# Rotation groups: GpSimd's gathers and the searches run one group further ahead, and ScalarE scales the one-hot rows of B

**Trace summary.** How to read it: one execution, slowest core, us unless ns; L and a number is a source line. 1 busy time by engine, 2 the same in 40 slices (tenths; PEclk the granted TensorE clock), 3 DMA queues, 4 the chain that set the end, 5 groups by cost and what they waited for, 6 DMA issues and landing times.

```text
span 1168.5 us, 26373 instructions
## 1 busy us (share of the span) xinstructions
PE 987.0 (84%) x6320; PEld 834.4 (71%) x6321; DVE 759.9 (65%) x2641; ACT 572.3 (49%) x1610; POOL 616.1 (53%) x1040
## 2 busy tenths in 40 slices
PE   0789967999999999999987609888889989999996
PEld 0466647778888888888755409878879877777785
DVE  3574575888888888888757744344345456666664
ACT  2366623555555555555527625444455534444442
POOL 5940435666666666666505643656642244545543
PEclk9899987999999999999999859999999989999998
DMA  8203103621000000002215442333322122222221
GB/s 245 49 1 91 60 12 87 195 81 28 15 15 15 21 22 15 15 15 21 22 54 165 146 143 92 122 105 106 104 85 67 57 76 89 90 84 85 90 87 56
DMA packets 64262, 85.60 MB, mean 73 GB/s; under 512 B 17687, under 2 KB 52404, under 8 KB 63982
## 3 DMA queue, kind: packets, MB, share of 16 engines
q1 hardware_dynamic: 44645, 43.16, 13.1%
q0 software_dynamic: 18624, 40.41, 11.8%
q10 hardware_dynamic: 966, 1.74, 0.5%
HBM read 53.76 MB, written 33.01 MB: 74 GB/s over the span
## 4 chain that ended last, share of the span: by engine, by line
PE 42%; DVE 18%; issue 16%; POOL 9%; DVEq 6%; ACT 4%; DMA 3%; SPq 1%; another core or an unknown queue 0%; POOLq 0%; ACTq 0%
PE banks L1760 9%; PE banks L1770 9%; DVEq L1367 5%; PE banks L1604 5%; PE banks L1550 3%; PE banks L1478 3%; PE banks L1540 3%; PE banks L1594 3%; POOL R L536 2%; DVE R L1404 2%; DVE R L1412 2%; PE banks L1497 2%; DVE R L1054 2%; DMA R<-in_x_dram 1%; PE banks L1712 1%
## 5 line engine op out<-in xcount | busy, mean ns | idle before, releaser
L1760 PE MATMUL banks<-R 128*128 128x128 f32 x1696 | 213.6, 280 | 11.0 <-issue 8.6
L1770 PE MATMUL banks<-R 128*128 x848 | 202.9, 382 | 17.2 <-ACT R L877 17.2
L1760 PEld LDWEIGHTS banks<-R 128*128 128x128 f32 x1696 | 201.5, 195 | 16.4 <-issue 13.8
L877 ACT ACTIVATE R<-banks,b1c 128x128 f32<-128x128 f32 x424 | 131.0, 369 | 126.1 <-PE banks L1760 102.9
L1770 PEld LDWEIGHTS banks<-R 128*128 128x128 f32 x848 | 153.9, 191 | 36.9 <-issue 20.2
L867 ACT ACTIVATE R<-banks,bet_c,gam_c 128x128 f32<-128x128 f32 x212 | 85.6, 455 | 122.8 <-PE banks L1751 76.5
L615 POOL DMA_INDIRECT send_d<-R,slot_all x98 | 96.5, 984 | 79.2 <-issue 60.8
L1390 DVE COPY R<-R 128x1024 f32 x106 | 76.5, 722 | 82.6 <-issue 72.0
L1604 PE MATMUL banks<-R 128*128 128x128 f32 x768 | 107.5, 283 | 16.6 <-DVE R L1093 8.7
L628 POOL DMA_INDIRECT first_d<-R,dest_now x54 | 60.9, 1127 | 115.0 <-DVE R L1396 107.1
L1604 PEld LDWEIGHTS banks<-R 128*128 128x128 f32 x768 | 95.6, 191 | 34.1 <-DVE R L1093 19.7
(11 more groups left out here) (319 smaller groups left out, 1792.6 us busy)
## 6 DMA issues: line engine op xcount, KB each, us to landing
R<-send_d SPq DMA_DIRECT2D x106, 131.0 KB
R<-in_L_ffn_W_dram SPq DMA_DIRECT2D x16, 512.0 KB
R<-in_x_dram SPq DMA_DIRECT2D x6, 1024.0 KB, 14.7
R<-in_x_dram SPq DMA_DIRECT2D x12, 512.0 KB
rec_d<-R SPq DMA_DIRECT2D x1, 3125.0 KB
send_d<-zrow SPq DMA_DIRECT2D x14, 131.0 KB
send_d<-R,slot_all POOLq DMA_INDIRECT x98
R<-incl_d,R POOLq DMA_INDIRECT x76
```

What stands on the lines that cost most here:

```text
L877: last = nc.scalar.activation(hT[b][:, c, :], bank[2 + 2 * b + c // 2][:, (c % 2) * P:(c % 2 + 1) * P], ACT.Gelu, bias=b1c[:, bass.ds(e, 1 ...
L1760: last = mm(bank[2 + 2 * b + c // 2][:, (c % 2) * P:(c % 2 + 1) * P], w1c[b][:, kb, c * P:(c + 1) * P], xmT[b][:, kb * P:(kb + 1) * P], st ...
L1770: last = mm(bank[6 + b][:, 0:D], hT[b][:, c, :], w2s[:, bass.ds(e, 1), c, :].rearrange("p a h -> p (a h)"), start=(c == 0), stop=(c == H / ...
```

**Old kernel.**

| what | value |
|---|---|
| median of three executions | 1169.66 us |
| profiled execution, its own time / its span | 1170.39 us / 1168.5 us |
| PE busy | 987.0 us (84%) |
| DVE busy | 759.9 us (65%) |
| ACT busy | 572.3 us (49%) |
| POOL busy | 616.1 us (53%) |
| the rotation loop | 16 passes, from 191.2 us to 580.4 us |
| one pass, 391 to 415 us (24.0 us): PE, DVE, ACT, POOL busy | 22.25, 20.97, 13.45, 15.99 us |

**Task.**

```python
def step(mat, t):
    i, j, theta = t
    c, s = jnp.cos(theta), jnp.sin(theta)
    ri, rj = mat[i], mat[j]
    mat = mat.at[i].set(c * ri - s * rj)
    mat = mat.at[j].set(s * ri + c * rj)     # an index past the end writes nothing
    return (mat, None)
mat, _ = jax.lax.scan(step, jnp.eye(256), (src, dst, edge_weight))   # xn @ mat.T
...
x = x + _L0_gnn_ref(xn, edge_weight, src, dst) + _L0_mix_ref(xn[None], ...)[0]
x = x + _L0_ffn_ref(_layernorm(x)[None], ...)[0]     # 8 experts, top 2
```

**Patch.** The fields that POOL computes go into `ahead_fld`, a place of their own, and DVE copies them to `fld` at the start of a pass. POOL's loop and ACT's searches are each one group further ahead, with one more round of them in the prologue. ACT scales the one-hot rows (`scaled`) and DVE only adds them (`rows_read`). DVE and PE have a new order.

```diff
+        ahead_fld = chunk(6, G)
+        Ot = chunk(G, D, dt=BF16)
...
@@ SyncE, ahead of the loads of the expert weights
-            sp.wait_ge(S["recs_in"], 2 * 16 * G)
-            sp.wait_ge(S["rows_in"], 3 * 16 * G)
+            sp.wait_ge(S["recs_in"], 3 * 16 * G)
+            sp.wait_ge(S["rows_in"], 4 * 16 * G)
...
@@ GpSimd
                 pool.wait_ge(S["recs_in"], k * (16 * G) + 16 * G)
-                at_least(pool, S["swapped"], k)
+                at_least(pool, S["taken"], k)
+                at_least(pool, S["TB_psum"], k)
...
             gather_steps(1)
             gather_blocks(2)
             pool.sem_inc(S["B_ready"], 1)
+            fields(1)
+            gather_steps(2)
+            gather_blocks(3)
             with pool.Fori(0, n) as k:
-                fields(k + 1)
-                gather_steps(k + 2)
-                gather_blocks(k + 3)
+                fields(k + 2)
+                gather_steps(k + 3)
+                gather_blocks(k + 4)
...
@@ ScalarE
+            def scaled(k, which, gs):
+
+                act.wait_ge(S["Ot_ready" if which else "Rt_ready"], k + 1)
+                if which == 0:
+                    act.wait_ge(S["GT_psum"], k * 2 + 2)
+                else:
+                    act.wait_ge(S["B_ready"], k + 1)
+                into, ones_, by = ((Bmat, Rt, c_cs), (Both, Ot, c_co))[which]
+                for g in gs:
+                    last = nc.scalar.activation(into[:, g, :], ones_[:, g, :], ACT.Copy, scale=by[:, g:g + 1])
+                last.then_inc(S["scaled_rows"], 1)
...
             search_in(1, range(G))
             search(2, range(G))
+            search_in(2, range(G))
+            search(3, range(G))
             act.sem_inc(S["Y_done"], 2)
...
             with act.Fori(0, n) as k:
                 moved_GT(k)
-                search_in(k + 2, (0, 1))
+                search(k + 4, (0, 1))
                 better(k, 0)
                 apply_v(k, 0)
-                search_in(k + 2, (2, 3))
+                search(k + 4, (2, 3))
+                scaled(k, 0, (0, 1))
                 better(k, 1)
-                search(k + 3, (0, 1))
+                search_in(k + 3, (0, 1))
                 apply_v(k, 1)
+                scaled(k, 0, (2, 3))
                 better(k, 2)
-                search(k + 3, (2, 3))
+                search_in(k + 3, (2, 3))
                 apply_v(k, 2)
+                scaled(k, 1, (0, 1))
                 better(k, 3)
+                scaled(k, 1, (2, 3))
                 apply_v(k, 3)
...
@@ VectorE
+            def take_fields(k):
+
+                dve.wait_ge(S["flds_ready"], k + 1)
+                nc.vector.tensor_copy(fld[:, 0:6, :].rearrange("p a g -> p (a g)"), ahead_fld.rearrange("p a g -> p (a g)"))\
+                    .then_inc(S["taken"], 1)
+                dve.wait_ge(S["taken"], k + 1)
...
             def other_rows(k):
                 for g in range(G):
-                    last = TS(Both[:, g, :], col0[:, :], c_o[:, g:g + 1], c_co[:, g:g + 1], ALU.is_equal, ALU.mult)
-                last.then_inc(S["B_own"], 1)
+                    last = TS(Ot[:, g, :], col0b, c_o[:, g:g + 1], None, ALU.is_equal)
+                last.then_inc(S["Ot_ready"], 1)
...
             def rows_read(k):
 
-                dve.wait_ge(S["B_own"], k + 1)
-                dve.wait_ge(S["Rt_ready"], k + 1)
-                dve.wait_ge(S["GT_psum"], k * 2 + 2)
-                for g in range(G):
-                    last = STT(Bmat[:, g, :], Rt[:, g, :], c_cs[:, g:g + 1], Both[:, g, :], ALU.mult, ALU.add)
-                last.then_inc(S["B_ready"], 1)
+                dve.wait_ge(S["scaled_rows"], k * 4 + 4)
+                TT(Bmat[:, :, :], Bmat[:, :, :], Both[:, :, :], ALU.add).then_inc(S["B_ready"], 1)
...
                 swap(k)
+                take_fields(k1)
+                slot_masks(k1)
                 factor(k, 0)
                 targets_rows(k)
                 other_rows(k)
+                find_hits(k1, (0, 1))
                 factor(k, 1)
                 apply_m(k, 0)
-                rows_read(k)
+                find_hits(k1, (2, 3))
                 factor(k, 2)
-                slot_masks(k1)
-                find_hits(k1, (0, 1))
+                find_latest(k1)
                 apply_m(k, 1)
-                find_hits(k1, (2, 3))
                 factor(k, 3)
-                find_latest(k1)
+                mark_latest(k1)
                 apply_m(k, 2)
-                mark_latest(k1)
                 factor(k, 4)
                 other_part(k1)
+                rows_read(k)
                 apply_m(k, 3)
                 factor(k, 5)
                 build_L(k1)
...
@@ TensorE
                 residual(k, 0)
+                spread_targets(k + 1)
                 better(k, 0)
                 apply_v(k, 0)
                 residual(k, 1)
                 apply_m(k, 0)
                 better(k, 1)
-                spread_targets(k + 1)
                 residual(k, 2)
```

More of the change, by code:

```diff
@@ L278, in gnn_layer @@
                   "mix_psum mix_acc LT_psum o1_psum W_done o2_psum Y_done V_psum V_done M_psum M_done "
-                  "blk_seen rows_in pos_seen recs_in sought_next found_own flds_own flds_ready TB_psum marks_ready Lready B_own B_ready GT_psum GT_done Rt_ready ST_ready Y_ready D_psum D_done "
+                  "blk_seen rows_in pos_seen recs_in sought_next found_own flds_own flds_ready taken Ot_ready scaled_rows TB_psum marks_ready Lready B_own B_ready GT_psum GT_done Rt_ready ST_ready Y_ready D_psum D_done "
                   "incl_out ends_out rec_out rstd_ready stats_own setup_dve ngroups combT_ok comb_pe comb_dve parts_own setup_own wrg_ok x2_psum x2_done "
@@ L310, in bcast_row @@
             return ap.rearrange("(a n) -> a n", a=1).broadcast_to([P, n])
-        sub, v1, v2, v3, lim, isj, sg, twin, dj, tgt, oth, cs, co, csb, cob, single, lastw = [fld[:, i, :] for i in range(17)]
+        tgt, oth, cs, co, lim, single, csb, cob, lastw, sub, v1, v2, v3, isj, sg, twin, dj = [fld[:, i, :] for i in range(17)]
+        a_tgt, a_oth, a_cs, a_co, a_lim, a_single = [ahead_fld[:, i, :] for i in range(6)]
         posA, posB = pos[:, 0, :], pos[:, 1, :]
@@ L568, in fields @@
                 TSp(v3, slotnum[:, :], total[:, :], None, ALU.is_lt)
-                TSp(lim, sub, -1.0, prow[:, :], ALU.mult, ALU.add)
+                TSp(a_lim, sub, -1.0, prow[:, :], ALU.mult, ALU.add)
                 level(2, TTp(isj, sub, r_g, ALU.add))
@@ L575, in fields @@
                 TTp(v1, v1, v3, ALU.mult)
-                TTp(oth, r_j, dj, ALU.subtract)
+                TTp(a_oth, r_j, dj, ALU.subtract)
                 TTp(sg, r_s, sg, ALU.mult)
                 TTp(twin, twin, r_e, ALU.subtract)
[L579 to L584, removed]
+                level(4, TTp(a_tgt, dj, r_i, ALU.add))
+                TSp(a_single, twin, 1.0, None, ALU.add)
+                TTp(a_cs, r_c, v1, ALU.mult)
+                TTp(a_co, sg, v1, ALU.mult)
+                level(5, TSp(a_tgt, a_tgt, -NOROW, None, ALU.add))
+                level(6, TTp(a_tgt, a_tgt, v1, ALU.mult))
                 TSp(slotnum[:, :], slotnum[:, :], float(CAP * G), None, ALU.add)
-                level(7, TSp(tgt, tgt, NOROW, None, ALU.add))
-                nc.gpsimd.tensor_copy(tb16, tgt).then_inc(S["flds_ready"], 1)
+                level(7, TSp(a_tgt, a_tgt, NOROW, None, ALU.add))
+                nc.gpsimd.tensor_copy(tb16, a_tgt).then_inc(S["flds_ready"], 1)
             pool.wait_ge(S["ngroups"], 1)
@@ L1030, in done @@
                 dve.wait_ge(S["dve"], k * PER + (base2 + i))
+            def take_fields(k):
[3 more added lines that the diff above has]
+                dve.wait_ge(S["taken"], k + 1)
             def slot_masks(k):
-                dve.wait_ge(S["flds_ready"], k + 1)
                 for g in range(G):
@@ L1139, in _ @@
             dve.wait_ge(S["xn_ready"], NG12 + 1)
+            take_fields(0)
             slot_masks(0)
@@ L1236, in _ @@
                 apply_m(n, g)
-            dve.wait_ge(S["recs_in"], n * (16 * G) + 2 * 16 * G)
-            dve.wait_ge(S["rows_in"], n * (16 * G) + 3 * 16 * G)
+            dve.wait_ge(S["recs_in"], n * (16 * G) + 3 * 16 * G)
+            dve.wait_ge(S["rows_in"], n * (16 * G) + 4 * 16 * G)
+            dve.wait_ge(S["flds_ready"], n + 2)
             dve.wait_ge(S["Y_ready"], n + 1)
```

**Effect.** The kernel now needs 0.74% more time.

The changed kernel takes 1177.43 us (median of 9 runs, 1175.71 to 1181.13) against 1169.5 us before (10 runs): a ratio of 1.0074, 95% interval 1.0059 to 1.0089. By the ratio it is slower by 8.7 us, by the medians alone by 7.9 us.

The account below looks back on a forecast made before the run. PE was taken as nearly the bound in the loop, 22.3 us busy in a pass of 23.9. Terms -11 - 3 + 5 + 7 + 1.5 came to nearly nothing: 1169 us, range 1160 to 1178.

Parts of the forecast that it names:

- a loop faster by 14 us: In the 16 passes: 0.7 us a pass net, 11 us, and another 3 us from first passes not waiting for fields.
- a start slower by about 13.5: Prologue and first pass: 5 us before PE's first `transform`, 7 us at `search_in(3)`, 1.5 us for slow landings.
- A start of added work: Prologue's added round: first `transform` starts near 196 instead of 191.2, 5 us lost; ACT's `search_in(3)` ahead of `apply_v`, 7 us more.
- slow landings: At the start, gathered blocks landing slowly among the weight loads may cost another 1 or 2 us; 1.5 in the sum.
- PE's gaps behind `factor` and the fields: In the loop, two waits of `better` for DVE's `factor`, 0.95 us a pass, and one for POOL's fields, 0.2, all removed.
- What the new order gives back: In each pass, ACT's scaling and DVE's crowded end take back part of the closed gaps, leaving 0.7 us a pass net.
- The two returns that were named: ACT scaling two rows before `better(k, 1)` holds PE 0.3 to 0.4 us; `rows_read`, about 1.2 us, pushes `factor(k, 5)` and `build_L`.
- First passes that no longer wait for fields: The loop's first passes, which lost more than the others, no longer wait for POOL's fields: another 3 us gained.

**Why the prediction was right or wrong.**

The prediction was of no change, 1169 us (1160 to 1178): a loop faster by 14 us, against a start slower by about 13.5. The kernel takes 1177.43 us, 0.74% or 8.7 us more than before. The main cause of the slowdown is the start, which cost 8.3 us by the trace: when ScalarE's searches of the prologue were moved 15 us forward and nothing else, 7.0 us of the 8.7 came back (ratio 1.0014 instead of 1.0074). A cost of the start was forecast, and a larger one; what failed is the gain that was to pay for it. The loop gained nothing: passes 1 to 15 took 363.86 us against 362.16, 1.7 us more. (8.3 and 1.7 us are read from one execution each; they add up to 10.0 us, a little more than the 8.7 us between the times.)

**A start of added work (predicted 12 us, and 1.5 more for slow landings): right in kind, too large, one link wrong.** The first `transform` was to wait 5 us until both added searches of ScalarE were over. It waited 2.4 us more than before (5.3 against 2.9 us): the signal that stands behind them in ScalarE's program, a `sem_inc`, went out at 190.83 us, while the first of them was running, and PE began at once, though the second search ran until 194.4:

```profile
189.74 0.46 ACT L722 ACTIVATE R<-R,sought_in 128x200 f32<-128x200 f32 x1 [13.92 <-DMA R<-incl_d,R]
...
190.83 3.78 PE L1611 MATMUL banks<-R 128*128 128x128 f32 x16 [5.30 <-ACTq L827]
...
194.22 0.19 ACT L713 ACTIVATION_READ_ACCUMULATOR R<-R,sought 128x1 f32 x1
```

Then the first pass was to stall 7 us because the search in the blocks of group 3 would meet them before they landed. It stalled 6.4 us, but one step earlier, in `search(4)`, which needs the group counter that GpSimd advances only in the last part of its added round. The kernel after:

```profile
202.24 0.23 POOL L537 TENSOR_SCALAR sought<-sought 128x4 f32<-128x4 f32 x1 [0.19 <-POOL R L534]
202.50 0.71 ACT L713 ACTIVATE R<-R,sought 128x500 bf16<-128x500 f32 x1 [7.13 <-POOL sought L537]
...
204.32 2.08 PE L1624 MATMUL banks<-R 128*128 128x128 f32 x8 [6.42 <-ACT R L802]
```

What a halt of PE costs beyond itself is in the last line: eight matmuls took 2.08 us, about 1.1 elsewhere. Table of stretches of the same kernel (us; busy and instructions of PE, PEld, DVE, ACT, POOL; PE's granted clock; DMA share, GB/s):

```profile
197.90:204.30 6.40, 0.00 (x0) 0.00 (x0) 1.03 (x4) 1.80 (x6) 4.44 (x10) 0.82 0.03 2
204.30:209.40 5.10, 5.06 (x20) 4.50 (x20) 2.59 (x8) 3.07 (x9) 4.17 (x9) 0.56 0.48 77
```

After 6.4 us without a matmul the granted clock was 0.56 for 5.1 us, near the lower of its two levels, 1.2 GHz, and 1.00 after that. The Trainium skill says the same (TensorE: Matmul & The Clock Gate, Part 1): an idle array is set to half rate and goes back only after a time at work. In all pass 0 took 33.01 us, 5.9 more than before, and with the 2.4 us of waiting the start cost 8.3 us. (In the two traces the first `transform` starts at about the same time, 190.83 and 191.18 us, because PE happened to be ready 2.7 us earlier in the changed one; a variant of the changed kernel had PE ready as late as before.)

**PE's gaps behind `factor` and the fields (predicted: 1.1 us a pass, all three closed): right.** The waits of `better` for VectorE fell from 8.7 to 2.4 us in nine passes, and the wait for the fields is gone. The 2.4 us are a new wait, ahead of the last `better` of a pass, 0.3 us each time.

**What the new order gives back (predicted 0.4 us a pass, for 0.7 net): the step that failed.** The two returns that were named are there and are small: `residual(k, 2)` waits 0.25 us for ScalarE, which now scales two rows first, and the crowded end of VectorE's pass costs PE the 0.3 us ahead of `better(k, 5)`. They do leave the 0.7 us: the one pass of the changed kernel in which `better(k, 0)` was copied on time took 23.23 us against 23.96, although the next level's copies were 0.6 us late in it. What the sum put at nothing is a third return, of some 1.0 us a pass. In all other passes after the first `residual(k, 1)` waited, some 1.1 to 1.2 us, for ScalarE's copies of `better(k, 0)`, and ScalarE for PE: in the pass begun at 394.37 us the copies started 2.0 and 3.5 us after `better` had, not 0.75 and 1.2. The prediction looked at whether each engine had time for its list; it did not ask what would run beside each handoff once GpSimd's gathers of blocks were shifted by nearly 8 us against the others (from 6.7 us ahead of a `transform` to 1.0 us behind it). With GpSimd's gathers of blocks held back by a chain of five small operations between the first and the second, those copies were on time and six passes in a row took 23.5 to 23.7 us instead of 24.3, which bears this cause out; with all four gathers later the delay met the next level's results instead and the common pass took 23.9 us; with PE's four short matmuls moved behind `better(k, 0)` it met their result and the second copy. The kernels with the gathers moved still took 1.0028 and 1.0049 of the time before, as other passes grew to 25 and 28 us. In the kernel before it met `better(k, 5)`:

```profile
361.21 1.14 PE L1604 MATMUL banks<-R 128*128 128x128 f32 x8
...
361.33 0.95 POOL L536 DMA_INDIRECT R<-incl_d,R  x1 [0.30 <-issue]
...
363.06 0.66 ACT L795 ACTIVATE R<-banks 128x256 f32<-128x256 f32 x2 [1.14 <-PE banks L1604]
```

There it cost little, 0.2 us a pass ahead of `transform`, because PE had L to transpose at that time. This could have been read ahead: a copy 1.85 us after `better` started, where the others of the same pass took 0.75.

**First passes that no longer wait for fields (predicted -3 us): about a third.** The two passes after the first took 49.11 us against 49.52 before; what they take above two common passes fell from 1.6 to 0.6 us. The slower ones late in the loop (24.35 and 24.68 us before) are gone, worth 1.1 us, and the one short pass gives another 1.0. The common pass is 0.3 us longer, 4.8 us in 15. Together that leaves the 1.7 us of loss.

**Open.** By what means GpSimd's gathers delay PE's results was not found. The trace gives PE's semaphore as what ended ScalarE's idleness, so ScalarE was not the late one; but the ends of matmuls are modelled in it, and whether PE finished late or its signal came late is not shown. The delay meets VectorE as well as ScalarE, it meets some results and not others near a gather (with two GpSimd memsets of 128x1024 as the pause, both copies of `better(k, 0)` were on time beside three gathers, the second while the last one ran), and in the kernel with the small pause it also met the end of a pass, where the gathers of records stand. What part ScalarE's scaling alone has in the time was not tried. No kernel was run in which the loop kept its good pass throughout: the pause took the room that GpSimd needed, 28 us passes came in, and the time stayed at 1.0028 of the kernel before. Nor were the early searches tried on the kernel before, so how much of what they gave back belongs to the change is read from the traces alone.

**What to carry to other kernels.**

Work that runs one round further ahead needs one more round before the loop; draw that round's own chain of work (here GpSimd's fields and two sets of gathers, with ScalarE's searches between them, from 187.2 to 207.7 us) and set its end against the first pass: to repay the 8.3 us of this start, each of 16 passes would have to gain half a microsecond. When a list of one engine is shifted against the others, look in the old trace for handoffs that are late without reason and ask which critical handoff will stand in that place after the shift. A pause or filler in an experiment must be checked for what it blocks: here two memsets cost more than all that was to be measured.

**What the runs showed of the hardware.**

- Results of PE reached ScalarE and VectorE 0.7 to 2.6 us late at certain times while GpSimd issued indirect gathers, with the reader idle and no record of another wait; moved gathers moved the delay. Other results beside gathers were on time.
- Two GpSimd memsets of 128x1024 float32 (0.97 us each) stretched a VectorE copy of 128x24 float32 from 0.18 to 2.56 us, in both kernels that had them. The Trainium skill (GPSIMD Engine Reference, section 1, Specifications) states that GpSimd shares its way to SBUF with VectorE, with contention for instructions in a 2-port mode or with two SBUF inputs; that the copy ran in such a mode is not shown here, the stretch is.
- A `sem_inc` of ScalarE did not wait for the activations ahead of it to end: PE was released at 190.83 us by one that stands behind activations which ended at 194.4 us.
- In the twelfth pass GpSimd stopped ahead of its second gather of blocks, with no wait in the program at that place, in the kernel before (1.5 us), in the changed kernel (2.1 us) and in the variants with the early searches alone, with the short matmuls moved and with the small pause (3.5 us ahead of the second gather, 2.1 us ahead of the first), so a single odd pass can be a fixed event of the program and not chance.
